# Full attention with row scores in two pairs of PSUM banks and scores by keys in three single banks

**Profile.** The page is one execution under the profiler, slowest core; times in us unless marked ns, Lnnn a source line. Parts: engine busy times, 40 slices in busy tenths (PEclk is TensorE's granted clock), DMA queues, the critical chain, the costliest instruction groups (busy, mean ns, idle before and its releaser), DMA issues. The chain is left out here.

```text
span 4062.0 us, 64407 instructions
## 1 busy us (share of the span) xinstructions
PE 3574.1 (88%) x18784; PEld 1993.9 (49%) x18785; DVE 2567.7 (63%) x5693; ACT 1584.1 (39%) x2173; POOL 1073.0 (26%) x1124
## 2 busy tenths in 40 slices
PE   5999997887877999899798799999999688699998
PEld 3655664664543555455455323333332354366665
DVE  2555554885656776667255588888885588344444
ACT  1223221333442555455344256666667232111111
POOL 0344343225661000000033400000000355344444
PEclk7999998998987999999899889999999555799999
DMA  2000000002336333332144632222221464322221
GB/s 87 13 19 13 19 14 10 9 10 76 124 124 116 106 91 92 93 98 85 43 142 157 157 83 85 84 86 85 85 84 32 121 211 143 117 65 65 66 64 47
DMA packets 248337, 327.37 MB, mean 81 GB/s; under 512 B 35746, under 2 KB 214146, under 8 KB 248066
## 3 DMA queue, kind: packets, MB, share of 16 engines
q1 hardware_dynamic: 235330, 285.40, 23.6%
q0 software_dynamic: 9024, 36.86, 2.3%
q10 hardware_dynamic: 3840, 3.15, 0.6%
HBM read 203.39 MB, written 121.36 MB: 80 GB/s over the span
## 5 line engine op out<-in xcount | busy, mean ns | idle before, releaser
L1239 DVE TENSOR_REDUCE full_mx<-full_psS 128x1 f32<-128x512 f32 x1024 | 649.1, 685 | 59.9 <-PE full_psS L1097 57.4
L1195 ACT ACTIVATE full_pT<-full_psT 128x1024 f32<-128x1024 f32 x512 | 496.3, 1021 | 217.3 <-PE full_psT L1119 214.1
L1239 DVE TENSOR_REDUCE causal_mx<-causal_psS 128x1 f32<-128x128 f32 (+3 forms) x1024 | 454.4, 486 | 166.2 <-PE causal_psS L1101 156.9
L1195 ACT ACTIVATE causal_pT<-causal_psT 128x1024 f32<-128x1024 f32 (+3 forms) x512 | 341.0, 705 | 304.8 <-PE causal_psT L1123 302.4
L1097 PE MATMUL full_psS<-full_ks,full_qs 96*128 96x512 bf16 x1024 | 360.9, 397 | 19.4 <-DMA full_ks<-parts_dram 19.2
L1097 PE MATMUL causal_psS<-causal_ks,causal_qs 96*128 96x128 bf16 (+3 forms) x1024 | 290.0, 318 | 28.4 <-DMA causal_ks<-parts_dram 19.9
L1119 PE MATMUL full_psT<-full_qs,full_ks 98*128 98x512 bf16 x1024 | 304.3, 382 | 6.9 <-issue 4.2
L1119 PE MATMUL causal_psT<-causal_qs,causal_ks 98*128 98x512 bf16 (+3 forms) x1024 | 262.2, 310 | 28.7 <-issue 23.6
L1136 PE MATMUL full_psO<-full_pT,full_vp 128*32 128x512 f32 x2048 | 273.6, 606 | 0.2
L1097 PEld LDWEIGHTS full_psS<-full_ks,full_qs 96*128 96x128 bf16 x1024 | 94.4, 97 | 336.0 <-DVE full_mx L1239 235.3
L2136 PE MATMUL exp_psY<-moe_w,exp_hidT 128*128 x1088 | 249.0, 382 | 1.8 <-ACT exp_hidT L2173 1.2
(11 more groups left out here) (264 smaller groups left out, 6184.9 us busy)
## 6 DMA issues: line engine op xcount, KB each, us to landing
exp_rt<-rows_dram SPq DMA_DIRECT2D x68, 386.0 KB, 3.0
parts_dram<-rot_parts SPq DMA_DIRECT2D x16, 1536.0 KB, 6.0
causal_qs<-parts_dram SPq DMA_DIRECT2D x384, 64.0 KB, 2.2
parts_dram<-mid_parts SPq DMA_DIRECT2D x16, 1536.0 KB, 6.0
full_qs<-parts_dram SPq DMA_DIRECT2D x384, 64.0 KB, 2.2
causal_ks<-parts_dram SPq DMA_DIRECT2D x360, 64.0 KB, 2.2
full_ks<-parts_dram SPq DMA_DIRECT2D x360, 64.0 KB, 2.2
x_res<-in_x SPq DMA_DIRECT2D x16, 512.0 KB, 4.1
```

The source lines that it names most:

```text
L1195: nc.scalar.activation(pT[:, u % 2, 2 * pr:2 * pr + 2, first_q(kt):T], psT[:, pr, :, first_q(kt):T], ACT.Exp, scale=HD ** -0.5).then_inc(e ...
L1239: nc.vector.reduce_max(mx[:, qt, h:h + 1], psS[:, bank(b - 1, False, ("S", n)), 0:seen(qt)], axis=AX.X).then_inc(max_done, 1)
```

**Old kernel.**

| what | value |
| --- | --- |
| time, median of 3 runs | 4065.55 us (4064.89 to 4068.71) |
| the profiled execution's own time | 4063.9 us |
| its span, from first to last instruction | 4062.0 us |
| busy in the span: TensorE, VectorE, ScalarE | 88%, 63%, 39% |
| busy in 2700 to 2800 us, inside the full attention: TensorE, VectorE, ScalarE | 97.34, 87.63, 67.87 us |
| granted TensorE clock in that stretch | 1.00 |
| row maxima ended in 2600 to 2800 us, 64 per item | 258, so 49.6 us per item |
| start of the values' matmuls in two neighbouring units | 2699.98 and 2702.82 us, so 2.84 us per unit |
| at the turn of an item: last normalization | starts 2713.61, takes 0.42 us |
| the first row score behind it | starts 2713.75 us |

**Task.**

```python
q = (src @ Wq + bq).reshape(B, T, N_HEAD, HEAD_DIM)
k = (src @ Wk + bk).reshape(B, T, N_HEAD, HEAD_DIM)
v = (src @ Wv + bv).reshape(B, T, N_HEAD, HEAD_DIM)
scale = HEAD_DIM ** (-0.5)
scores = jnp.einsum('bqhd,bkhd->bhqk', q, k) * scale
probs = jax.nn.softmax(scores, axis=-1)
attn = jnp.einsum('bhqk,bkhd->bqhd', probs, v).reshape(B, T, D_MODEL)
```

**Patch.** The full attention gets a function of its own; the causal attention keeps the old one. Row scores are made in tasks of two query tiles of one head: two matmuls write the two banks of a pair, and one `reduce_max` reads both and writes two maxima. There are two such pairs (four banks). The scores by keys go to three single banks in rotation, each matmul has its own semaphore step, and each exponential reads one bank. Transposes of maxima and outputs use the first bank of a pair. An empty entry at the end of an item's order keeps the rotation even. In the unit's order one task of two matmuls stands where one, then two, single matmuls stood. The diff is of the new function against the one it was copied from, cut to its core:

```diff
-        SLOTS = 3
+        SLOTS = 2
+        ROW_TASKS = [(h, qt) for h in range(NH) for qt in range(0, J, 2)]
+        NS = len(ROW_TASKS)
+        KEY_BANKS = 3
+        NT = U * G4
+        key_bank = [(t + 1) % KEY_BANKS for t in range(NT - 1)] + [2]
...
-        psS = ps("psS", [P, SLOTS, T])
-        psT = ps("psT", [P, 2, 2, T])
+        psS = ps("psS", [P, SLOTS, 2, T])
+        psT = ps("psT", [P, KEY_BANKS, T])
...
-        tiles_of = lambda u: range(NH * J * min(u, SPREAD) // SPREAD, NH * J * min(u + 1, SPREAD) // SPREAD)
+        tiles_of = lambda u: range(NS * min(u, SPREAD) // SPREAD, NS * min(u + 1, SPREAD) // SPREAD)
...
-            return order + [("O", GR - 1)]
+            return order + [("O", GR - 1)] + ([] if last else [("none", 0)])
...
             def scores_by_queries(b, i, p, n):
-                h, qt = divmod(n, J)
+                h, qt = ROW_TASKS[n]
...
-                out = psS[:, m, 0:seen(qt)]
-                last = nc.tensor.matmul(out, qs[p][0:KS, h, qt * P:(qt + 1) * P], ks[p][0:KS, h, 0:seen(qt)],
-                                        start=True, stop=not causal)
+                for half in range(2):
+                    last = nc.tensor.matmul(psS[:, m, half, :], qs[p][0:KS, h, (qt + half) * P:(qt + half + 1) * P],
+                                            ks[p][0:KS, h, :], start=True, stop=True)
                 last.then_inc(s_done, 1)
...
-            def scores_by_keys(b, p, u, pr):
+            def scores_by_keys(b, p, u, n):
                 g, kt = divmod(u, J)
-                pe.wait_ge(exp_done, 2 * U * b + max(2 * u + pr - 1, 0))
-                for n in range(2):
-                    h = G4 * g + 2 * pr + n
-                    last = nc.tensor.matmul(psT[:, pr, n, first_q(kt):T], ks[p][0:KX, h, kt * P:(kt + 1) * P],
-                                            qs[p][0:KX, h, first_q(kt):T], start=True, stop=not causal)
-                last.then_inc(st_done, 1)
+                t = G4 * u + n
+                m = key_bank[t]
+                users = [s for s in range(t) if key_bank[s] == m]
+                if users:
+                    pe.wait_ge(exp_done, NT * b + users[-1] + 1)
+                elif not (isinstance(b, int) and b == 0):
+                    pe.wait_ge(exp_done, NT * (b - 1) + max(s for s in range(NT) if key_bank[s] == m) + 1)
+                h = G4 * g + n
+                nc.tensor.matmul(psT[:, m, :], ks[p][0:KX, h, kt * P:(kt + 1) * P], qs[p][0:KX, h, :],
+                                 start=True, stop=True).then_inc(st_done, 1)
...
-            made = lambda part, all_: min((0, 1, 3, all_)[part], all_)
+            made = lambda part, all_: min((0, 1, 2, all_)[part], all_)
...
-                            scores_by_keys(b, p, u, part)
+                            for n in (2 * part, 2 * part + 1):
+                                scores_by_keys(b, p, u, n)
...
-            def exponentials(b, u, pairs):
-                for pr in pairs:
-                    act.wait_ge(st_done, 2 * U * b + 2 * u + pr + 1)
+            def exponentials(b, u, heads):
+                for n in heads:
+                    t = G4 * u + n
+                    act.wait_ge(st_done, NT * b + t + 1)
...
-                    nc.scalar.activation(pT[:, u % 2, 2 * pr:2 * pr + 2, first_q(kt):T], psT[:, pr, :, first_q(kt):T],
-                                         ACT.Exp, scale=HD ** -0.5).then_inc(exp_done, 1)
+                    nc.scalar.activation(pT[:, u % 2, n, :], psT[:, key_bank[t], :], ACT.Exp, scale=HD ** -0.5
+                                         ).then_inc(exp_done, 1)
...
-                    nc.vector.reduce_max(mx[:, qt, h:h + 1], psS[:, bank(b - 1, False, ("S", n)), 0:seen(qt)], axis=AX.X
+                    nc.vector.reduce_max(mx[:, qt:qt + 2, h], psS[:, bank(b - 1, False, ("S", n)), :, :], axis=AX.X
                                          ).then_inc(max_done, 1)
...
-                attention_phase(nc, k, "full", False)
+                full_attention_phase(nc, k)
```

More of the change, by code:

```diff
@@ L933, in _, with full_attention_phase, schedule, bank @@
             round_(rounds - 1, last=True)
+def full_attention_phase(nc, k):
+    with ExitStack() as ctx:
+        sb = lambda n, s, t=F32: ctx.enter_context(nc.sbuf_tensor(f"full_{n}", s, t))
+        sem = lambda n: nc.alloc_semaphore(f"full_{n}")
+        ps = lambda n, s: ctx.enter_context(nc.psum_tensor(f"full_{n}", s, F32))
+        B = k.B
+        half_B = B // 2
+        U = NH // G4 * J
+        GR = NH // G4
+        Q_PARTS, K_PARTS = (0, 0, 1, 0, 2, 1), (0, 1, 0, 2, 0, 1)
+        LOADS = len(Q_PARTS) + len(K_PARTS)
+        KX = KS + 2
+        VW = 2 * HD
+        SLOTS = 2
[4 more added lines that the diff above has]
+        key_bank = [(t + 1) % KEY_BANKS for t in range(NT - 1)] + [2]
+        qs = [sb(f"qs{i}", [P, NH, T], BF16) for i in range(2)]
+        ks = [sb(f"ks{i}", [P, NH, T], BF16) for i in range(2)]
+        vd = [sb(f"vd{i}", [P, J, C]) for i in range(2)]
+        vp = [sb(f"vp{i}", [P, J, NH, VW]) for i in range(2)]
+        pT = sb("pT", [P, 2, G4, T])
+        mx = sb("mx", [P, J, NH])
+        mrow = sb("mrow", [NH, 2, T], BF16)
+        o_sb = sb("o_sb", [P, T])
+        rec = sb("rec", [P, J, G4])
+        att = sb("att", [P, J, C])
+        one = sb("one", [P, 1])
+        psS = ps("psS", [P, SLOTS, 2, T])
+        psT = ps("psT", [P, KEY_BANKS, T])
+        psO = ps("psO", [P, T])
+        stack_loaded = [[sem(f"stack_loaded{i}_{g}") for g in range(GR)] for i in range(2)]
+        v_loaded = [sem(f"v_loaded{i}") for i in range(2)]
+        m_loaded = [sem(f"m_loaded{i}") for i in range(2)]
+        ones_done, k_ones, v_exp = sem("ones_done"), sem("k_ones"), sem("v_exp")
+        s_done, max_done, mT_done, mhi_done, mrow_done = (sem("s_done"), sem("max_done"), sem("mT_done"),
+                                                          sem("mhi_done"), sem("mrow_done"))
+        st_done, exp_done, pv_done = sem("st_done"), sem("exp_done"), sem("pv_done")
+        evac_done, oT_done, rec_done, att_done = sem("evac_done"), sem("oT_done"), sem("rec_done"), sem("att_done")
+        att_stored = sem("att_stored")
+        block = ctx.enter_context(nc.Block())
+        SPREAD = U - 1
+        OUT_AFTER = {J + 2: 0, 2 * J + 2: 1, U - 1: 2}
+        tiles_of = lambda u: range(NS * min(u, SPREAD) // SPREAD, NS * min(u + 1, SPREAD) // SPREAD)
+        def schedule(last):
+            order = []
+            for u in range(U):
+                order += [("S", n) for n in tiles_of(u) if not last]
+                order += [("M", 0)] if u == SPREAD and not last else []
+                order += [("O", OUT_AFTER[u])] if u in OUT_AFTER else []
+            return order + [("O", GR - 1)] + ([] if last else [("none", 0)])
+        BEFORE = [("S", n) for n in range(NS)] + [("M", 0)]
+        STEP, LAST_STEP = schedule(False), schedule(True)
+        assert len(STEP) % SLOTS == 0
+        def bank(b, last, what):
+            if isinstance(b, int) and b == -1:
+                return BEFORE.index(what) % SLOTS
+            return (len(BEFORE) + (LAST_STEP if last else STEP).index(what)) % SLOTS
+        def wait_for_bank(pe, b, last, what):
+            before = isinstance(b, int) and b == -1
+            here = BEFORE if before else LAST_STEP if last else STEP
+            earlier = [] if before else BEFORE if isinstance(b, int) and b == 0 else STEP
+            at = here.index(what) - SLOTS
+            while at >= -len(earlier) and (here[at] if at >= 0 else earlier[at])[0] == "none":
+                at -= SLOTS
+            if at < -len(earlier):
+                return
+            (kind, n), of = (here[at], b) if at >= 0 else (earlier[at], b - 1)
+            if kind == "S":
+                pe.wait_ge(max_done, NS * (of + 1) + n + 1)
+            elif kind == "M":
+                pe.wait_ge(mrow_done, of + 2)
+            else:
+                pe.wait_ge(att_done, GR * of + n + 1)
+        def load_stack(engine, b, p, g, stack):
+            dst, first, which = (qs[p], 0, Q_PARTS) if stack == "q" else (ks[p], CB, K_PARTS)
+            for n, part in enumerate(which):
+                src = k.parts_dram[b, part, first:first + CB].rearrange("n p t -> (n p) t")
+                src = src[g * G4 * HD:(g + 1) * G4 * HD].rearrange("(h e) t -> e h t", e=HD)
+                engine.dma_start(dst[n * HD:(n + 1) * HD, g * G4:(g + 1) * G4, :], src).then_inc(stack_loaded[p][g], 16)
+        @block.sync
+        def _(sp):
+            def load_group(b, p, g):
+                for stack in ("q", "k"):
+                    load_stack(sp, b, p, g, stack)
+            def load_v(b, p):
+                sp.dma_start(vd[p][:], k.v_dram[b]).then_inc(v_loaded[p], 16)
+            def load_maxima(b, p):
+                sp.wait_ge(mrow_done, b + 1)
+                for n in range(2):
+                    sp.dma_start(qs[p][KS + n:KS + n + 1, :, :].rearrange("o h t -> o (h t)"), mrow[:, n, :]
```

(214 more changed lines are left out.)

**After the run.** The edit cost 0.96% of the run time.

The changed kernel takes 4105.69 us (median of 4 runs, 4097.94 to 4107.37) against 4065.28 us: a ratio of 1.0096, with a 95% interval of 1.0084 to 1.0108. That is 40.4 us slower.

A forecast was written before the change was run, and what follows sets the result against it. Full attention was taken as bound by TensorE's own stream. Waits of 2.3 us x 15 items made 35, overlaps took back about 8, and the first item's 4 saved offset the last item's 4: 4092 us, between 4068 and 4118.

The forecast's parts named there:

- the fourth score by keys waits for the first exponential: Each unit: the fourth score reuses the first's bank and waits for its exponential; 1.0 us per item.
- The size of that wait, 0.07 us: Ordinary unit: bank free at 1.07 to 1.12 us, turn at 1.08; about 0.07 us lost in each of 14 units.
- copies of the outputs push the wait: Units behind an output copy: the copy pushes the next first exponential back, 0.5 us per item.
- cheaper maxima bring nothing on the way: VectorE: two-bank maxima save some 5 us per item, but on an engine that already waits.
- the paired rows do nothing else to TensorE's path: TensorE: the change leaves its work alone; row pairs cost only the item's start, 0.5 us.
- The end of the item: Item's end: values already wait for ScalarE, and two single exponentials for one pair add 0.3 us.
- at the start: Item's start: first row pair waits for the last normalization, and ScalarE paces a unit without values; 0.5 us.
- overlaps among these waits: Whole stage: overlaps among the per-item waits take back about 8 of 35 us.
- 4 us saved in the first item's maxima: First item: its maxima get cheaper and save about 4 us.
- The 4 us for the last item: Last item: its exponentials cost about 4 us.
- The way to a faster kernel: Fourth bank's wait hidden, cheaper maxima shorten opening and waits before transposed maxima: near 4054 us; chance of faster 0.08.

**Why the prediction was right, and what its sum missed.**

**The main cause, that the fourth score by keys waits for the first exponential, was right.** The prediction held that with three single banks a unit's fourth score takes over the bank of its first, and that the exponential there ends just about when the fourth score's turn comes. In the changed kernel that score's weights load 0.05 us behind the end of that exponential, unit after unit, and an ordinary unit (four heads, one tile of keys) takes 2.91 us instead of 2.84. Three kernels show that this is the cause. With single row banks and three key banks, where the fourth score comes one matmul sooner, the kernel took 4131.87 us, against 4062.03 for the kernel before beside it, and a unit 3.13 us. With a fourth key bank added to that and nothing else, it took 4063.37 us, the time of the kernel before (ratio 1.0001, 0.9991 to 1.0010), and a unit 2.84 us. With the changed kernel's fourth score moved two matmuls later, it took 4088.00 us and its ordinary units were back at 2.83 to 2.84 us.

The Trainium skill (Perfetto Trace Analysis, Optimization Strategy) says that consistent bubbles, the same gap repeating on the engine that should be saturated, "can mean there isn't enough SBUF/PSUM for the next tile to be allocated (buffer count, tile sizes)". The trace agrees: the same 0.07 us came back in unit after unit, and a longer form of it, 0.29 us, went away with one more PSUM bank.

**The size of that wait, 0.07 us, came out, but not from its parts.** The prediction read 0.42 us from a score's start to ScalarE's, added 0.60 for the exponential and 0.05 to 0.1 to the release, and set these 1.07 to 1.12 us against a turn at 1.08: that leaves 0.04 at most, and the rest it gave to the earlier weight load. The 0.42 is from a unit where ScalarE was still busy with a copy of the outputs. Timeline of the kernel before, that copy and the next unit:

```profile
2701.20 0.60 ACT L1201 ACTIVATE full_o_sb<-full_psO 128x512 f32<-128x512 f32 x1 [0.21 <-PE full_psO L1136]
...
2704.05 0.60 PE L1119 MATMUL full_psT<-full_qs,full_ks 98*128 98x512 bf16 x2
...
2704.76 1.94 ACT L1195 ACTIVATE full_pT<-full_psT 128x1024 f32<-128x1024 f32 x2 [0.98 <-PE full_psT L1119]
```

The copy ends at 2701.80 and the exponential starts at 2701.84. In the next unit, without a copy, it starts 0.49 us after the second score (near 2704.27), and in the changed kernel 0.49 us after the first. With 0.49 the parts make 1.14 us against 1.09, most of the 0.07. That the forecast met the number is partly luck.

**That copies of the outputs push the wait, 0.5 us per item, was right.** A unit behind ScalarE's copy of the summed outputs took 3.10 us, 0.19 more than an ordinary one, three times an item.

**That cheaper maxima bring nothing on the way was right; that the paired rows do nothing else to TensorE's path was incomplete.** VectorE waits for row scores 25.1 us in 200 against 8.9 before, so its saving had no taker. But the pair puts two matmuls where one stood between the first and the fourth score. That is why the whole change costs 40 us while three key banks with single row banks cost 70: the second row score shortens the wait in an ordinary unit from 0.29 to 0.07 us. The prediction had counted that distance (5 matmuls) without saying what it was worth. And the pairs have waits of their own for VectorE's maxima: with the fourth score moved later, 1.5 us of bank waits per item were gone, but the item got only 1.0 us shorter, since its start and the unit with six row scores each took 0.2 us longer.

**The end of the item: the wrong place, and a size that came near by luck.** The prediction gave 0.3 us for values that wait for two single exponentials in place of a pair. The time between the item's last two products with values, which it had read for this, grew by 0.05 us only (1.65 to 1.70). The unit ahead of it, at the turn, grew by 0.47 (3.37 to 3.84). Most of that is a choice in the code, which gives the item's last score the third bank instead of the one in rotation, so that it waits for the unit's second exponential: with that score in the bank of the first, the turn took 3.53 us, and an item 52.01 us instead of 52.40.

**What made the sum too small.** The prediction came to 27 us and 40.4 were measured. Its terms per item gave 2.3 us x 15 = 35, and the trace has 2.33 x 15 = 35: 0.9 for the fourth scores, 0.6 behind copies, 0.5 at the turn, 0.4 at the start and 0.1 in the unit with six row scores, against a forecast of 1.0, 0.5, 0.3, 0.5 and nothing. Then it took back 8 us for overlaps among these waits. None showed: in the changed kernel they stand in different stretches of TensorE's order and add up. And it counted 4 us saved in the first item's maxima, where the trace shows none: 40.8 us from the first row score to the start of the maxima's last step, in both kernels. With both corrected, 27 + 8 + 4 = 39 us, and the stage measured 39 us longer.

**The 4 us for the last item came out, for another reason.** The prediction laid them to the last item's exponentials. Behind the maxima's last step the last item took 47.2 us against 43.2, but with all exponentials single and a fourth key bank it took 41.0, less than before. So the third bank cost the 4 us, by the same wait as elsewhere; the single exponentials cost nothing there.

**The way to a faster kernel**, that the fourth bank's wait stays hidden and cheaper maxima shorten the opening and each item's end, fell on both points: the wait showed in each unit, and the opening did not get shorter.

**What to carry to other kernels.**

Count, in the order of the saturated engine, the instructions between two uses of a buffer, and compare that stretch with producer, release and consumer of the buffer, each with its delay: here five matmuls of 0.217 us (1.09 us) stood against 0.49 to the exponential's start, 0.60 for it and 0.05 to the weight load (1.14 us), and the wait, 0.07 us in an ordinary unit and 0.26 behind a copy, was about 22 of the 40 us. Read each delay in a unit where nothing else holds the engine. One buffer more or two independent instructions in between closed that wait. With single row banks the fourth key bank was worth 68 us, so it should not be spent on an engine that already waits. Waits that a trace shows on one in-order engine in different stretches add up; taking one away can bring out another behind it, as here, where 1.5 us of waits gave back 1.0.

**What the runs showed of the hardware.**

A maximum over two banks is a little cheaper than two over one where they run in a row, and in the opening, where nothing but row scores and maxima runs, even that was lost. Timeline of the opening, VectorE, before:

```profile
2318.08 27.59 DVE L1239 TENSOR_REDUCE full_mx<-full_psS 128x1 f32<-128x512 f32 x46 [17.88 <-PE full_psS L1097]
```

And in the changed kernel, the opening, three maxima out of it, and two in a row of an ordinary unit:

```profile
2313.97 36.77 DVE L1242 TENSOR_REDUCE full_mx<-full_psS 128x2 f32<-128x1024 f32 x31 [18.95 <-PE full_psS L1104]
...
2323.45 1.23 DVE L1242 TENSOR_REDUCE full_mx<-full_psS 128x2 f32<-128x1024 f32 x1
2324.60 1.22 DVE L1242 TENSOR_REDUCE full_mx<-full_psS 128x2 f32<-128x1024 f32 x1
2324.74 1.04 PE L1104 MATMUL full_psS<-full_ks,full_qs 96*128 96x512 bf16 x2 [0.26 <-DVE full_mx L1242]
2325.81 1.23 DVE L1242 TENSOR_REDUCE full_mx<-full_psS 128x2 f32<-128x1024 f32 x1
...
2706.68 2.36 DVE L1242 TENSOR_REDUCE full_mx<-full_psS 128x2 f32<-128x1024 f32 x2
```

By the listed means of single instructions, 2 x 0.685 against 1.222 us, a pair would save 0.15 us. In a row it is less. 512 elements take 27.59 / 46 = 0.60 us, so two take 1.20. For 1024 the second of two starts 2.36 - 1.22 = 1.14 us after the first: 0.06 us saved. In the opening the two-bank maxima start 1.15 and 1.21 us apart in turn (2323.45, 2324.60, 2325.81), and the whole stretch has a mean of 36.77 / 31 = 1.19 us. The late one starts when the second matmul of its pair has just ended, by its modelled end (2324.74 + 1.04 = 2325.78). The granted TensorE clock was 0.50 there in both kernels (2320 to 2350 us), the lower of its two levels, 1.2 GHz, and the two matmuls of a pair start 0.40 us apart, against 0.22 in the middle of the stage. The first maximum also starts later, 1.15 us after the first row score against 0.72, since it needs two. So nothing of the saving is left in the 40.8 us.

ScalarE shows the same: four single exponentials in a row take 2.06 us and two of double size 1.94, so splitting costs 0.06 us a pair, where 0.603 against 1.021 us by themselves had suggested 0.18. The Trainium skill (Perfetto Trace Analysis, Optimizing Scalar/DVE Operations) says that a part of the profiled latency overlaps with the next instruction. The trace agrees: 0.685 us for a maximum over 512 elements by itself, 0.60 in a row.
